# Recommender kernel: four bag rows of one field per 128 samples fetched by SyncE instead of GpSimd

## The edit

The last chunk (fields 24 and 25) gets buffers of its own, `shared`, one per unit and field; the other 24 fields go round 12 slots. Of field 24, bag rows 0 to 3 are no longer gathered by GpSimd. SyncE loads their indices, reads them into registers for one sample after the other, and issues one transfer of one row of 256 bytes for each. Each weight piece is now loaded after a fixed number of these samples (6 or 10); the transfers belong to the pass being gathered, the weight pieces to the pass before it. After the last pass's rows the remaining pieces are loaded. VectorE waits for the rows of both engines. The arithmetic is the same.

```diff
-    SLOTS = 13
     WSLOTS = 4
-    assert FEATS % P == 0 and DIM * FPC == P and WIDE * FIELDS % SLOTS == 0 and FIELDS % SLOTS == 0
+    assert FEATS % P == 0 and DIM * FPC == P and FPC == 2 and BAG == 8
     assert WIDE_PASSES * WIDE + NARROW_PASSES == BATCH // P
     IDX_HALF = 7
+    LENT = (4, 0)
+    LAST = CHUNKS - 1
+    OWN = FIELDS - FPC
+    SLOTS = 12
+    LOADED = 4
+    QUARTERS = 4
+    QUARTER = P // QUARTERS
+    assert OWN % SLOTS == 0 and max(LENT) <= LOADED
...
+    BASE = SLOTS + WIDE * FPC
...
+        idx_sp = sb("idx_sp", [P, WIDE * LOADED], r_x.dtype)
         rows = sb("rows", [P, SLOTS, BAG * DIM])
+        shared = sb("shared", [P, WIDE, FPC, BAG * DIM])
...
+        def indices_of(engine, tile, s, units):
+            _, vals = nc.values_load_multi_w_load_instructions(
+                tile[s:s + 1, 0:units * LOADED], engines=[engine], min_val=0, max_val=VOCAB - 1,
+                skip_runtime_bounds_check_because="every index names a row of the table")
+            return vals
...
+            def column(to, at, idx, u, col):
+                return pool.indirect_dma_start(
+                    out=to[:, at * DIM:(at + 1) * DIM], out_offset=None, in_=table,
+                    in_offset=bass.IndirectOffsetOnAxis(ap=idx[:, u, col:col + 1], axis=0))
             def gather(p, units):
                 for n, (g, u, f) in enumerate(field_order(units)):
                     if (g, u, f) == (0, 0, 0):
                         pool.wait_ge(idx_a_loaded, p * 16 + 16)
                     if (g, u, f) == (IDX_HALF, 0, 0):
                         pool.wait_ge(idx_b_loaded, p * 16 + 16)
                     idx, g0 = (idx_a, 0) if g < IDX_HALF else (idx_b, IDX_HALF)
                     col = ((g - g0) * FPC + f) * BAG
-                    s = n % SLOTS
-                    pool.wait_ge(fields_pooled, fields_before(p, units) + (n + 1))
-                    pool.sem_inc(fields_begun, 1)
-                    for b in range(BAG):
-                        pool.indirect_dma_start(
-                            out=rows[:, s, b * DIM:(b + 1) * DIM], out_offset=None, in_=table,
-                            in_offset=bass.IndirectOffsetOnAxis(ap=idx[:, u, col + b:col + b + 1], axis=0),
-                        ).then_inc(rows_landed[s], 16)
+                    if g == LAST:
+                        pool.wait_ge(fields_pooled, BASE + fields_before(p, units))
+                        pool.sem_inc(fields_begun, 1)
+                        for b in range(LENT[f], BAG):
+                            column(shared[:, u, f, :], b, idx, u, col + b).then_inc(pool_landed[u][f], 16)
+                    else:
+                        freed = n - SLOTS + 1 if n >= SLOTS else n - SLOTS + 1 - FPC
+                        if n < SLOTS and units == WIDE:
+                            freed = n - SLOTS + 1 - WIDE * FPC
+                        pool.wait_ge(fields_pooled, fields_before(p, units) + (BASE + freed))
+                        pool.sem_inc(fields_begun, 1)
+                        for b in range(BAG):
+                            column(rows[:, n % SLOTS, :], b, idx, u, col + b).then_inc(rows_landed[n % SLOTS], 16)
...
+                    if g == LAST:
+                        if LENT[f] < BAG:
+                            dve.wait_ge(pool_landed[u][f], (p + 1) * ((BAG - LENT[f]) * 16))
+                        for q in range(QUARTERS):
+                            if LENT[f]:
+                                dve.wait_ge(sp_landed[u][q], (p + 1) * (LENT[f] * QUARTER * 16))
+                        source = shared[:, u, f, :]
+                    else:
+                        dve.wait_ge(rows_landed[n % SLOTS],
+                                    rows_before(p, units) + (n // SLOTS + 1) * BAG * 16)
+                        source = rows[:, n % SLOTS, :]
                     nc.vector.tensor_reduce(
                         out=pooled[:, g, u, f * DIM:(f + 1) * DIM],
-                        in_=rows[:, n % SLOTS, :].rearrange("p (b d) -> p d b", b=BAG),
+                        in_=source.rearrange("p (b d) -> p d b", b=BAG),
...
+            def load_own_idx(p, units):
+                src = r_x[bass.ds(first_sample(p, units), units * P), FIELDS - 2, 0:LOADED]
+                sp.dma_start(idx_sp[:, 0:units * LOADED].rearrange("s (u b) -> s u b", u=units),
+                             src.rearrange("(u s) b -> s u b", s=P)).then_inc(idx_sp_loaded, 16)
...
-            def one_pass(p, units, after, after_units):
+            def next_piece(p, j, more):
+                if j + WSLOTS < PIECE_COUNT or more:
+                    piece_used(p, j)
+                    load_piece((j + WSLOTS) % PIECE_COUNT)
+            def fetch(units, s):
+                row_of = indices_of(SP_ENGINE, idx_sp, s, units)
+                for u in range(units):
+                    for b in range(LENT[0]):
+                        sp.dma_start(shared[s:s + 1, u, 0, b * DIM:(b + 1) * DIM],
+                                     table[bass.ds(row_of[u * LOADED + b], 1), :]
+                                     ).then_inc(sp_landed[u][s // QUARTER], 16)
+            def stage(p, units, after, after_units, before, step):
+                sp.wait_ge(idx_sp_loaded, p * 16 + 16)
+                sp.sem_inc(sp_fetch_begun, 1)
+                for s in range(P):
+                    fetch(units, s)
+                    if before is not None and s % step == step - 1 and s // step < PIECE_COUNT:
+                        next_piece(before, s // step, True)
+                    if s == P * 2 // 3 and after is not None:
+                        sp.wait_ge(fields_pooled, fields_before(p, units) + (BASE + IDX_HALF * units * FPC))
+                        load_idx(after, after_units, 0)
+                assert before is None or P // step >= PIECE_COUNT
                 if after is not None:
-                    sp.wait_ge(fields_pooled,
-                               fields_before(p, units) + (SLOTS + IDX_HALF * units * FPC))
-                    load_idx(after, after_units, 0)
-                for j in range(PIECE_COUNT):
-                    if j == 1 and after is not None:
-                        sp.wait_ge(fields_pooled, fields_before(p, units) + (SLOTS + units * FIELDS))
-                        load_idx(after, after_units, 1)
-                    if j + WSLOTS < PIECE_COUNT or after is not None:
-                        piece_used(p, j)
-                        load_piece((j + WSLOTS) % PIECE_COUNT)
+                    load_own_idx(after, after_units)
+                    sp.wait_ge(fields_pooled, fields_before(p, units) + (BASE + units * FIELDS))
+                    load_idx(after, after_units, 1)
             load_idx(0, WIDE, 0)
+            load_own_idx(0, WIDE)
             load_idx(0, WIDE, 1)
             for j in range(WSLOTS):
                 load_piece(j)
-            with sp.Fori(0, WIDE_PASSES - 1) as p:
-                one_pass(p, WIDE, p + 1, WIDE)
-            one_pass(WIDE_PASSES - 1, WIDE, WIDE_PASSES, 1)
-            with sp.Fori(WIDE_PASSES, PASSES - 1) as p:
-                one_pass(p, 1, p + 1, 1)
-            one_pass(PASSES - 1, 1, None, None)
+            stage(0, WIDE, 1, WIDE, None, None)
+            with sp.Fori(1, WIDE_PASSES - 1) as p:
+                stage(p, WIDE, p + 1, WIDE, p - 1, 6)
+            stage(WIDE_PASSES - 1, WIDE, WIDE_PASSES, 1, WIDE_PASSES - 2, 6)
+            stage(WIDE_PASSES, 1, WIDE_PASSES + 1, 1, WIDE_PASSES - 1, 10)
+            stage(WIDE_PASSES + 1, 1, None, None, WIDE_PASSES, 6)
+            for j in range(PIECE_COUNT):
+                next_piece(PASSES - 1, j, False)
```

More of the change, by code:

```diff
@@ L27, in build_rec @@
     AX_X = mybir.AxisListType.X
+    SP_ENGINE = mybir.EngineType.SP
     P = 128
     BATCH, FIELDS, BAG = r_x.shape
-    DIM = table.shape[1]
+    VOCAB, DIM = table.shape
     FEATS = FIELDS * DIM
@@ L72, in build_rec, with units_before @@
     OUT0 = [sum(COLS[1:i]) for i in range(2 * BLOCKS)]
+    def units_before(p, units):
+        return p * WIDE if units == WIDE else p + WIDE_PASSES * (WIDE - 1)
     def first_sample(p, units):
-        return p * (WIDE * P) if units == WIDE else p * P + WIDE_PASSES * (WIDE - 1) * P
+        return units_before(p, units) * P
     def fields_before(p, units):
-        return p * (WIDE * FIELDS) if units == WIDE else p * FIELDS + WIDE_PASSES * (WIDE - 1) * FIELDS
+        return units_before(p, units) * FIELDS
     def rows_before(p, units):
-        per_unit = FIELDS // SLOTS * BAG * 16
-        return p * (WIDE * per_unit) if units == WIDE else p * per_unit + WIDE_PASSES * (WIDE - 1) * per_unit
+        return units_before(p, units) * (OWN // SLOTS * BAG * 16)
     def field_order(units):
         return [(g, u, f) for g in range(CHUNKS) for u in range(units) for f in range(FPC)]
+    BASE = SLOTS + WIDE * FPC
     LATER = sum(r * c for r, c in list(zip(ROWS, COLS))[1:])
@@ L116, in build_rec @@
         hidden = sb("hidden", [P, HMAX, WIDE * P])
```

(16 more changed lines are left out.)

## The computation

```python
# r_x: (2048, 26, 8) int32 row numbers, emb_table: (125000, 64) float32
pooled = emb_table[x].sum(axis=2)              # a field is the sum of its bag of 8 rows
feat = pooled.reshape(x.shape[0], -1)          # 26 * 64 = 1664 features
for w1, b1, w2, b2 in (...):                   # hidden widths 1024, 1024, 512
    h = relu(feat @ w1 + b1)
    feat = relu(h @ w2 + b2 + feat)
return sigmoid(feat @ lin_w + lin_b)
```

## Where the time went without the edit

| | before |
|---|---|
| time, median of 3 runs | 4268.26 us (4268.01 to 4269.78) |
| span of the profiled execution | 4274.2 us |
| GpSimd busy | 3148.3 us, 74% of the span |
| TensorE busy, matmuls | 2085.2 us, 49% |
| VectorE busy | 570.0 us, 13% |
| ScalarE busy | 277.3 us, 6% |
| moved by the software queue (gathers) | 109.26 MB |
| moved by SyncE's hardware queue (weights, indices) | 308.42 MB |
| a weight piece (twelve per pass) | 1536 to 3584 KB |

### Its profile

One profiled execution on the slowest core, in us unless ns is written; L12 is line 12 of the kernel. 1 busy time (PEld: TensorE's weight loads), 2 busy tenths in 40 slices (PEclk: granted clock), 3 DMA queues, 4 the chain that ended last, 5 costly groups with the idle time before them and its releaser, 6 DMA issues.

```text
span 4274.2 us, 27895 instructions
## 1 busy us (share of the span) xinstructions
PE 2085.2 (49%) x9803; PEld 1759.2 (41%) x9803; DVE 570.0 (13%) x768; ACT 277.3 (6%) x671; POOL 3148.3 (74%) x3334
## 2 busy tenths in 40 slices
PE   0111299113971149711595116941279312896619
PEld 0101187102861138501484105831168201776619
DVE  0011011011111011111111101111112101121201
ACT  0000011000110001100011000100011000111101
POOL 7777777777777777777777777777777777777770
PEclk9555599556995569855798558975589655998859
DMA  4112145122452124421344213432145221455524
GB/s 155 27 27 58 28 154 187 28 58 59 140 169 59 26 71 129 169 59 26 94 124 150 59 26 124 142 103 59 26 127 161 82 58 27 139 183 187 207 58 161
DMA packets 233877, 419.67 MB, mean 98 GB/s; under 512 B 59444, under 2 KB 89477, under 8 KB 233733
## 3 DMA queue, kind: packets, MB, share of 16 engines
q1 hardware_dynamic: 127072, 308.42, 19.5%
q0 software_dynamic: 106496, 109.26, 13.0%
q10 hardware_dynamic: 164, 0.05, 0.0%
HBM read 417.50 MB, written 0.01 MB: 98 GB/s over the span
## 4 chain that ended last, share of the span: by engine, by line
POOL 61%; issue 20%; PE 18%; DMA 1%; POOLq 0%; DVE 0%; ACT 0%; DVEq 0%
POOL rows L185 61%; PE sums L328 17%; PE first_sum L295 1%; DMA rows<-in_emb_table,idx_b 0%; DVE pooled L210 0%; POOLq L181 0%; DMA rows<-in_emb_table,idx_a 0%; PE first_sum L343 0%; POOLq L183 0%; PE turned L275 0%; DMA idx_a<-in_r_x 0%; ACT feat L393 0%; POOLq L100 0%; POOLq L190 0%; DVE presum L233 0%
## 5 line engine op out<-in xcount | busy, mean ns | idle before, releaser
L185 POOL DMA_INDIRECT rows<-in_emb_table,idx_a x1792 | 1695.0, 946 | 548.7 <-issue 545.6
L185 POOL DMA_INDIRECT rows<-in_emb_table,idx_b x1536 | 1452.6, 946 | 468.4 <-issue 467.8
L275 PE MATMUL turned<-ident,pooled 128*128 128x128 f32 x208 | 64.7, 406 | 2164.4 <-DVE pooled L210 2121.9
L275 PEld LDWEIGHTS turned<-ident,pooled 128*128 128x128 f32 x208 | 31.2, 189 | 2196.7 <-DVE pooled L210 2149.1
L328 PE MATMUL sums<-hidden,weights 128*128 128x256 f32 (+1 forms) x4680 | 930.3, 358 | 0.0
L328 PEld LDWEIGHTS sums<-hidden,weights 128*128 128x128 f32 x4680 | 804.1, 190 | 125.6 <-issue 34.6
L210 DVE TENSOR_REDUCE pooled<-rows 128x64 f32<-128x512 f32 x416 | 420.7, 1018 | 2430.3 <-DMA rows<-in_emb_table,idx_b 1679.0
L328 PE MATMUL sums<-feat,weights 128*128 128x256 f32 (+1 forms) x2808 | 544.0, 356 | 0.0
L295 PE MATMUL first_sum<-feat,weights 128*128 128x256 f32 (+1 forms) x1872 | 525.9, 452 | 12.2 <-ACT feat L393 12.2
L328 PEld LDWEIGHTS sums<-feat,weights 128*128 128x128 f32 x2808 | 485.0, 190 | 56.4
L295 PEld LDWEIGHTS first_sum<-feat,weights 128*128 128x128 f32 x1872 | 432.3, 256 | 89.5 <-issue 11.2
(11 more groups left out here) (8 smaller groups left out, 1.3 us busy)
## 6 DMA issues: line engine op xcount, KB each, us to landing
weights<-in_w SPq DMA_DIRECT2D x27, 3584.0 KB
weights<-in_w SPq DMA_DIRECT2D x27, 3072.0 KB
weights<-in_w SPq DMA_DIRECT2D x18, 3328.0 KB
weights<-in_w SPq DMA_DIRECT2D x18, 1664.0 KB
rows<-in_emb_table,idx_a POOLq DMA_INDIRECT x1792, 2.5
rows<-in_emb_table,idx_b POOLq DMA_INDIRECT x1536, 2.4
weights<-in_w SPq DMA_DIRECT2D x9, 1792.0 KB
weights<-in_w SPq DMA_DIRECT2D x9, 1536.0 KB
```

The costliest lines, as they stand in the source:

```text
L185: pool.indirect_dma_start(out=rows[:, s, b * DIM:(b + 1) * DIM], out_offset=None, in_=table, in_offset=bass.IndirectOffsetOnAxis(ap=idx[:, ...
L275: last = nc.tensor.transpose(turned[:, k % 2, u * P:(u + 1) * P], pooled[:, k, u, :], ident[:, :])
```

## On the chip

The kernel now needs 7.7% more time.

The kernel became slower: 4595.87 us, median of 4 runs (4595.24 to 4596.63), against 4268.52 us before. The ratio is 1.0767, with a 95% interval of 1.0751 to 1.0782, that is 327 us more. The profiled execution has a span of 4594.8 us.

What follows compares the result with a forecast made beforehand. The prediction took GpSimd to bound the kernel and SyncE's added work to fit. From 4268 us it took 80 for 64 gathers and added 4 for the last pass: 4192 us, range 4178 to 4560.

Steps and rivals of the forecast that it cites:

- 3.2 us per sample: SyncE in a wide pass: eight transfers at 2.4 us plus eight register loads, 410 us per pass, said to fit.
- GpSimd bounds the kernel before, at 1.25 us per gather: GpSimd's gathers: 1.250 us each, wait for issue included, accounting for 4161 of 4268 us.
- Taking 64 gathers away is worth 80 us: GpSimd: four of 208 gathers fewer per 128 samples, 64 in all at 1.250 us, saving 80 us.
- A single-row transfer costs SyncE 297 ns: SyncE's transfers, priced from the result's store: 231 + 37 + 29 = 297 ns, eight taking 2.4 us.
- A register load is worth 0.1 us per index, 0.8 us per sample: SyncE's eight register loads per wide sample: no row priced them; estimated 0.1 us each, some three times a register MOVE.
- A wide pass of SyncE is its samples and nothing more: SyncE's wide pass: about 3.2 us per sample gives 410 us, which fits within GpSimd's 510 us.
- The prediction's own alternative: SyncE slower: 4.2 us per sample ends near 4420 us, 5.2 us near 5400 us; chance of slower overall 0.37.
- Weight pieces go out about every 19 us, and TensorE has slack for it except in the last pass: Weight reloads on SyncE: a piece about every 19 us, with TensorE having slack in every pass except the last.
- The 23 us given to a piece: Weight reloads: a 3.5 MB piece at 153 GB/s takes 23 us, at times less.
- 4 us lost in the last pass: Last pass: the first pieces' reload starts later; with the last stretch at 291 GB/s, 4 us lost.
- A queue held up by weight pieces would cost as much as a slow SyncE: Transfer queue: weight pieces holding it up would work like slow SyncE issue; chance of slower overall 0.37.

## Afterwards

### Why the prediction was wrong

The main cause: a sample of a wide pass costs SyncE 4.13 us plus small stalls, where GpSimd needs 3.98 us per sample (408 gathers of 1.25 us for 128 samples), so SyncE sets every pass. The prediction gave SyncE 3.2 us per sample, expected GpSimd to stay the limit and the time to fall to 4192 us; it rose to 4595.87 us, above the range. A wide pass went from 520 to 552 us and a narrow one from 260 to 306 us. Of the 552 us, 128 samples at 4.13 us are 529, the twelve weight pieces 5 and the handover between two passes 8; the last 10 us are short stalls in SyncE's instruction stream, and no run shows what causes them. Seven times 32 and twice 46 are 316 of the 327 us lost; the rest lies mostly in the first pass, which ended 42 us later: SyncE starts on it at 20 us and is once held up for 8.8 us. With three bag rows per sample handed to SyncE instead of four, 3.34 us per sample (42 samples in 140.1 us), the kernel took 4213.18 us against 4268.35 before, so the crossing lies between three rows and four.

Point by point:

- *GpSimd bounds the kernel before, at 1.25 us per gather.* Right. With the register work of SyncE reduced (registers loaded once per stage, or fixed addresses), GpSimd bounded again and the kernel took 4189.4 and 4189.7 us.
- *Taking 64 gathers away is worth 80 us.* Right in size, 79 us in those two kernels, but only while SyncE keeps up. In the changed kernel the relief went into waiting: GpSimd waited 285.5 us for VectorE to free slots, and VectorE 1034.9 us for SyncE's rows.
- *A single-row transfer costs SyncE 297 ns.* This is the step that failed. The three durations were right within 6 ns (37, 29 and 225 against 37, 29 and 231 for the store of the result they were read from), but an engine's pace is the distance between starts: 0.41 us, with 0.05 + 0.04 + 0.03 us between the instructions. Eight transfers take 3.3 us, not 2.4, and this 0.9 us turned a margin of 0.8 us (3.98 less 3.2) into an excess.
- *A register load is worth 0.1 us per index, 0.8 us per sample.* Right in size for wide passes, by luck: it was scaled from a register move of 29 ns per index, but eight indices come with one TENSOR_LOAD of 0.79 us. It does not scale per index: four indices in a narrow pass took 0.57 us. So a narrow sample costs about 2.25 us (ten in 22.3 to 22.5), more than half of a wide one, and the narrow passes lost more for their length. The Trainium skill, in "DMA: Bandwidth & Descriptors", section "Latency and other measured facts", gives a floor of about 600 ns for such a load; here the load of four indices lies a little below it, 567 ns at the median, and that of eight above, 794 ns; for this kernel the measured values decide.
- *A wide pass of SyncE is its samples and nothing more.* This left out the handover. SyncE can only start on a pass when VectorE has summed all of the previous one; that is 7.8 us without a single transfer where the loop goes round and 4 to 5 us elsewhere, once in each pass, and twelve weight pieces add some 0.45 us each. The prediction's own alternative, with 4.2 us per sample and a time near 4420 us, named the right mechanism and fell 176 us short of the measured time, for these costs, for the stalls and for the narrow passes, which it took for half a wide one.
- *Weight pieces go out about every 19 us, and TensorE has slack for it except in the last pass.* The interval was 26 us and TensorE did wait, 311 us in all, but the slack was there: loading the pieces after four samples instead of six took the waiting down to 26 us, and the time went up by 11 us. The 23 us given to a piece came from 153 GB/s, the traffic of a whole 50 us stretch with the gathers in it; shorter stretches of the kernel before moved up to 342 GB/s (1200 to 1220 us). No term of the sum rested on it.
- *4 us lost in the last pass.* Too much, and it hardly matters: from the end of VectorE's last wait to the end of the execution it was 108.8 us against 106.5, so 2.3 us. In the two kernels in which SyncE kept up with less register work, from the start of the last gather to the end, it was 110.0 and 109.5 us against 109.0, so 1 us at most.
- *A queue held up by weight pieces would cost as much as a slow SyncE.* This did not happen in a way that counts. With the reloaded pieces cut to a small part, which left 27% of the queue's traffic, the kernel took 4586.31 us, 10 us less.

Two waits that had grown, TensorE's for weights (311 us) and VectorE's for the lent rows (1035 us), looked alike as causes. The chain told them apart, with SyncE's sequencer on 72% of it, and loading the weight pieces sooner, which took TensorE's wait away and gained nothing, confirmed it.

What stays open is how the 0.9 us over budget could be won back in a kernel that still fetches the right rows. The two runs that removed register work each removed both loads and arithmetic, so neither prices one alone; the trace of the changed kernel puts them at 0.8 us per sample for the load and 0.04 us and a gap of 0.04 per transfer for the arithmetic.

### What to carry to other kernels

When work moves to an engine that only issues transfers, compare its pace with that of the engine relieved: start to start for each instruction, register operations and gaps included, times the count, plus what it must wait for once per pass. Here a margin of a fifth, left after adding bare durations, was used up by the gaps between instructions, and one unit less moved (three rows instead of four) was the difference between 8% slower and 1% faster. A long wait that appears on another engine is not a cause by its length: TensorE's 311 us of waiting for weights held 1% of the chain here, and taking nearly all of them away gained nothing.

### What the runs showed of the hardware

- A single-row transfer of 256 bytes with a computed address took SyncE 0.41 us start to start; 0.33 to 0.39 us without the arithmetic instruction ahead of it, and 0.30 to 0.40 us with a fixed address. The transfer instruction alone had a median of 225 ns, whether the row is 256 bytes here or 1 KB in the result's store (231 ns), while a weight piece of 1.5 to 3.5 MB took 410 ns.
- 1024 such transfers in a wide pass, among 34 MB of weights on the same queue, did not measurably delay GpSimd's gathers: 944 ns each against 946 before, and 2.5 us from issue to landing at the median of the lent field's, as before (2.4 to 2.5). One case stands apart: at the end of the kernel with three rows lent, SyncE began on eight weight pieces 3.9 us before the last gather started, and it took 6.4 us until that gather's rows could be summed, against 2.4. The trace shows the coincidence, not the cause. The Trainium skill, in "Trainium Kernel Development and Optimization", section "Key Constraints", says that issuing from several engines only saves the sequencer's issue time, as all share the same DMA engines. These runs agree as far as they go: sequencer time was all that was traded here, 1.25 us of GpSimd for 128 rows against 128 x 0.41 = 52 us of SyncE, its register loads not counted.
- Reading registers from SBUF is charged per instruction more than per value: 0.57 us for four values, 0.79 us for eight.
